# A four-layer graph network: weight folding placed in the edge rounds, a flag in two parts, the first sum begun on two groups of nodes, and the gates' last chunk ahead of node groups

## The diff under test

The weights are loaded from the 13th edge block on into free columns of the count matrix (before: after the rounds, into `wb`), and turned, folded and split in six steps, one in each of rounds 7 to 12 (TensorE `fold_step`, ScalarE `keep_fold`, all in bank 7). The flag is made in two parts: one on the lists, inside round 13, for the general path of the edge sums; one that also knows the largest degree, after the degree factors are under way, read by VectorE and ScalarE in the fourth chunk of the first sum. The scaling of node groups, their high and low parts, the widening of the first sets and the row products are interleaved, so that the first set needs two of seven groups; the last three row products stand inside the first chunk. Bias parts are split in chunk 1. In the gates, the node groups 3 and 4 and the first two groups turned back move behind the last chunk, one scaling goes from ScalarE to VectorE; near the end of the third layer the node groups 3 and 4, the scaling of group 2 and some statistics stand earlier, as does one widening on ScalarE.

```diff
+FLAG_FROM = 13
+RAW_FROM = 12
+FOLD_FROM = 7
+FOLD_STEPS = 6
...
# SyncE
+                if e == RAW_FROM:
+                    sp.dma_start(raw[0], p["L1_gnn_W_in"]).then_inc(s["raw_in"], 16)
+                    sp.dma_start(raw[1], p["L1_gnn_W_out"]).then_inc(s["raw_in"], 16)
+                    sp.dma_start(raw_ih, p["L1_gnn_w_ih"].rearrange("(g p) n -> p g n", g=3)).then_inc(s["raw_in"], 16)
+                    sp.dma_start(raw_hh, p["L1_gnn_w_hh"].rearrange("(g p) n -> p g n", g=3)).then_inc(s["raw_in"], 16)
...
# ScalarE
+                if 0 <= g - FOLD_FROM < FOLD_STEPS:
+                    keep_fold(g - FOLD_FROM)
...
-            for i, (g, n) in enumerate(GROUPS):
-                act.wait_ge(s["nodes_made"], i + 1)
-                nc.scalar.activation(f_hi[:, g:g + n, :], xn[:, g:g + n, :], ACT.Copy).then_inc(s["f_hi_made"], 1)
...
-            keep_row(0)
...
-            taken = flag_of(act)
+            high_nodes(0, 1)
+            keep_row(0)
+            high_nodes(2, 3)
+            widen_set(0, 0, 0, 1)
+            keep_row(1)
+            high_nodes(4)
+            keep_row(2, 3)
+            high_nodes(5, 6)
+            widen_set(0, 0, 0, 3)
+            keep_row(4, 5, 6)
...
-                if c == 6:
-                    scaled(1, 1)
-                if c == 7:
-                    scaled(1, 2)
-            nc.scalar.activation(small[:, 0:1], mean_w[:, :], ACT.Sqrt)
...
+            keep_back(1, 1)
+            scaled(1, 2)
             act.wait_ge(s["bu_made"], 1)
-            keep_back(1, 1)
             hidden(0, 0)
             keep_back(1, 2)
+            nc.scalar.activation(small[:, 0:1], mean_w[:, :], ACT.Sqrt)
             deviations(1, 1)
...
             high_part(2, 2)
+            widen_set(3, 0, 0, 1)
             deviations(2, 1)
             act.wait_ge(s["l2_y"], NC)
-            widen_set(3, 0, 0, 1)
...
# VectorE
-            dve.wait_ge(s["flag_made"], 1)
-            nc.vector.tensor_scalar(g_flag, bank[3][0:1, 0:1], 0.0, None, ALU.is_gt).then_inc(s["flag_made"], 1)
-            taken = flag_of(dve)
-            general_one_hots(dve, 0, taken, ...)
+            general_one_hots(dve, 0, bad_lists, ...)
...
+            scaled_nodes(0)
+            dve.wait_ge(s["flag_made"], 1)
+            nc.vector.tensor_scalar(g_flag, bank[3][0:1, 0:1], 0.0, None, ALU.is_gt).then_inc(s["flag_made"], 1)
+            scaled_nodes(1)
...
-            first_sets(0)
...
+            conv(0, 0, 0, 0)
+            low_nodes(0, 1)
+            scaled_nodes(2, 3)
+            low_nodes(2)
+            conv(0, 0, 0, 2)
+            low_nodes(3)
+            scaled_nodes(4)
+            low_nodes(4)
+            scaled_nodes(5, 6)
+            low_nodes(5, 6)
...
+                if c == 1:
+                    bias_parts()
+                if c == 3:
+                    flags.append(flag_of(dve))
...
+                if c == 6:
+                    scaled(1, 1)
...
# TensorE
+                if 0 <= g - FOLD_FROM < FOLD_STEPS:
+                    fold_step(g - FOLD_FROM)
+                if g == FLAG_FROM:
+                    pe.wait_ge(s["flag_part"], 1)
+                    pe.wait_ge(s["ea_kept"], g)
+                    mm(bank[5][0:1, 400:401], g_bad[:QL, :], mean_w[:QL, 0:1], start=True, stop=True).then_inc(s["flag_lists"], 1)
...
-            pe.wait_ge(s["raw_in"], 64)
-            for g in range(3):
-                n = 4 if g < 2 else 1
-                for i in range(n):
-                    last = nc.tensor.transpose(bank[g][:, i * D:(i + 1) * D], raw[:, 2 + 4 * g + i, :], ident[:, :])
-                last.then_inc(s["raw_t"], 1)
...
-            for i in range(6):
-                last = mm(bank[i // 4][:, i % 4 * D:(i % 4 + 1) * D], raw[:, i % 2, :], wt[f"wih{i}"], start=True, stop=True)
...
-            row(0, dis_part)
+            row(0, 1, 2, 3)
...
                 if c == 0:
+                    row(4, 5, 6)
+                if c == 1:
...
-                    if c in (2, 3, 4, 6, 7):
-                        k = (2, 3, 4, 6, 7).index(c)
-                        node_group(1, k, "gate_y", chunks_for[k])
+                    if c in (2, 3, 4):
+                        node_group(1, c - 2, "gate_y", chunks_for[c - 2])
...
-                    if c in (6, 7):
-                        back_group(1, c - 6)
+                    if c == NC - 1:
+                        back_group(1, 0)
+                        node_group(1, 3, "gate_y", chunks_for[3])
+                        back_group(1, 1)
...
             hidden1(0)
+            node_group(1, 4, "gate_y", chunks_for[4])
             back_group(1, 2)
```

More of the change, by code:

```diff
@@ L214, in gnn_program @@
         edge_rows = eaT[bias_rows, :].bitcast(BF16)[:, NP:2 * NP]
-        raw = wb[:, 0:11 * D].rearrange("p (w n) -> p w n", w=11)
+        raw_ih = counts_all[:, 19:22, RAW_AT:RAW_AT + 8 * D].bitcast(F32)
+        raw_hh = counts_all[:, 19:22, RAW_AT + 8 * D:RAW_AT + 12 * D].bitcast(F32)
+        raw = [late(18, 0, D), late(18, D, D)] + [late(19 + w // 2, w % 2 * D, D) for w in range(6)] + [late(19 + g, 2 * D, D) for g in range(3)]
         C_B1, C_B2, C_BIH, C_BHH, C_L2B1, C_L2B2, C_L2B3, C_L3B0, C_L3B1, C_U, C_L2BU = \
@@ L250, in gnn_program @@
         g_loaded = [sem(f"g_loaded{k}") for k in range(8)]
-        g_rounded = {k: sem(f"g_rounded{k}") for k in (1, 2, 3, 5, 6, 7)}
+        g_rounded, o_rounded = sem("g_rounded"), sem("o_rounded")
         g_rows_in = {k: sem(f"g_rows_in{k}") for k in (0, 1, 2, 3, 5, 6, 7)}
@@ L321, in gnn_program @@
         LOOKS = {(0, c): (2 * c, 2 * c + 1) for c in range(NC)}
-        LOOKS.update({(1, c): (2 * NC + 1 + c,) if c else (2 * NC, 2 * NC + 1) for c in range(NC - 1)})
-        LOOKS.update({(2, c): (3 * NC + 2 * c - 2, 3 * NC + 2 * c - 1) for c in range(1, 6)})
+        LOOKS.update({(1, c): (2 * NC + c - 1,) for c in range(1, NC - 1)})
+        LOOKS.update({(2, c): (3 * NC + 2 * c - 4, 3 * NC + 2 * c - 3) for c in range(1, NC - 1)})
         assert sum(len(a) for a in LOOKS.values()) == len(ALIKE)
@@ L611, in _ @@
             sp.wait_ge(s["ea_made"], NE)
[L612 to L620, removed]
+            with sp.If(flag_of_lists(sp)):
+                sp.wait_ge(s["a_kept"], 1)
                 sp.dma_start(deg_d.rearrange("(a n) -> a n", a=1), eaT[DE:DE + 1, :]).then_inc(s["deg_again"], 16)
@@ L801, in keep_xw, with keep_fold @@
                 nc.scalar.activation(xn[:, g:g + n, :], bank[7][:LO, 0:n * D].rearrange("p (h f) -> p h f", h=n), ACT.Copy).then_inc(s["xw_kept"], 1)
+            def keep_fold(i):
+                if i < 3:
+                    n = 4 if i < 2 else 1
+                    act.wait_ge(s["raw_t"], i + 1)
+                    last = nc.scalar.activation(wl1[:, (3 + 4 * i) * D:(3 + 4 * i + n) * D], bank[7][:, 0:n * D], ACT.Copy)
+                    if i == 2:
+                        nc.scalar.activation(cols[:, C_BF:C_BF + 3], bank[7][:, FOLD_AT:FOLD_AT + 3], ACT.Copy).then_inc(s["fold_kept"], 1)
+                    last.then_inc(s["raw_kept"], 1)
+                    return
+                act.wait_ge(s["fold_made"], i - 2)
+                if i == 3:
+                    nc.scalar.activation(bias_f, bank[7][bias_rows, 0:3 * D], ACT.Copy).then_inc(s["bias_kept"], 1)
+                else:
+                    g, n = ((0, 4), (4, 2))[i - 4]
+                    nc.scalar.activation(wl1[:, (3 + g) * D:(3 + g + n) * D], bank[7][:, 0:n * D], ACT.Copy).then_inc(s["fold_kept"], 1)
             act.wait_ge(s["starts_made"], 1)
@@ L907, in _ @@
             act.wait_ge(s["w_in"], 14 * 16)
-            taken = flag_of(act)
+            high_nodes(0, 1)
[8 more added lines that the diff above has]
+            keep_row(4, 5, 6)
             def hidden_state(c, done):
                 nc.scalar.activation(wa[:, chunk(c)], wb[:, chunk(c)], ACT.Relu, bias=cols[:, C_B1:C_B1 + 1]).then_inc(s[done], 1)
-            for c in range(NC):
+            for c in range(1, NC):
                 widen_set(0, c // 2, c % 2, 1)
-                if c:
-                    act.wait_ge(s["sum_kept"], c)
-                    hidden_state(c - 1, "fm_kept")
+                act.wait_ge(s["sum_kept"], c)
+                hidden_state(c - 1, "fm_kept")
                 widen_set(0, c // 2, c % 2, 3)
+                if c == 3:
+                    taken = flag_of(act)
             with act.If(taken):
-                act.wait_ge(s["g_kept"], 2)
+                act.wait_ge(s["g_kept"], 1)
                 for c in range(NC - 1):
@@ L1203, in _ @@
             dve.wait_ge(s["dve_w"], landed.next())
[L1205 to L1209, removed]
-            dve.wait_ge(s["flag_made"], 1)
-            nc.vector.tensor_scalar(g_flag, bank[3][0:1, 0:1], 0.0, None, ALU.is_gt).then_inc(s["flag_made"], 1)
-            taken = flag_of(dve)
-            general_one_hots(dve, 0, taken, lambda c: nc.vector.tensor_copy(eaT[0:DE + 1, chunk(c)], bank[c][0:DE + 1, 0:CH]))
-            with dve.If(taken):
```

(113 more changed lines are left out.)

124 lines of the change are left out of this document (64 added, 60 removed).

## The program it belongs to

```python
x = layernorm(x + gcn(x, W1, b1, W2, b2))        # two neighbour sums, scaled by 1/sqrt(degree)
x = layernorm(x + gated(x, W_in, W_out, w_ih, w_hh, ...))
x = layernorm(x + edge_mlp(x, edge_attr, u, w1, b1, w2, b2, w3, b3))
x = layernorm(x + sage(x, Ws0, Wn0, b0, Ws1, Wn1, b1))   # two neighbour sums

def gated(h):                                    # one step
    feat_in, feat_out = h @ W_in.T + b_in, h @ W_out.T + b_out
    a = concat(seg_mean(feat_in[src], dst), seg_mean(feat_out[dst], src))
    gi, gh = a @ w_ih.T + b_ih, h @ w_hh.T + b_hh
    r, z = sigmoid(i_r + h_r), sigmoid(i_z + h_z)
    return (1 - z) * tanh(i_n + r * h_n) + z * h
```

## Where the time went without the edit

| | us |
|---|---|
| median of 3 runs | 809.48 |
| lowest, highest | 809.37, 810.81 |
| profiled execution | 809.25 |
| span of its profile | 807.2 |
| TensorE matmuls busy in the span | 710.7 (88%) |
| VectorE busy | 580.3 (72%) |
| ScalarE busy | 331.4 (41%) |

### Profiler output for the unedited kernel

The page is one execution under the profiler, slowest core; times in us unless marked ns, Lnnn a source line. Parts: engine busy times, 40 slices in busy tenths (PEclk is TensorE's granted clock), DMA queues, the critical chain, the costliest instruction groups (busy, mean ns, idle before and its releaser), DMA issues.

```text
span 807.2 us, 18491 instructions
## 1 busy us (share of the span) xinstructions
PE 710.7 (88%) x7630; PEld 636.1 (79%) x7630; DVE 580.3 (72%) x878; ACT 331.4 (41%) x594; POOL 25.5 (3%) x44
## 2 busy tenths in 40 slices
PE   4477767888889999899979999979979999999994
PEld 2367767888879999899979996545549997799994
DVE  6999999999876877777777774766576543145654
ACT  0365555656653323422473323464343233332243
POOL 4600000000000000000000000000000000000000
PEclk9867899999979999999999999999999999999997
DMA  4455677777530000000000000000000000000001
GB/s 103 134 145 149 183 216 215 193 213 197 130 86 11 1 1 2 0 1 1 1 23 1 1 1 2 1 13 1 0 26 1 0 0 1 1 1 1 1 26 55
DMA packets 48320, 43.14 MB, mean 53 GB/s; under 512 B 25989, under 2 KB 30759, under 8 KB 48167
## 3 DMA queue, kind: packets, MB, share of 16 engines
q1 hardware_dynamic: 35660, 39.80, 17.8%
q10 hardware_dynamic: 11932, 0.81, 1.0%
q0 software_dynamic: 640, 1.29, 0.6%
HBM read 39.08 MB, written 2.00 MB: 51 GB/s over the span
## 4 chain that ended last, share of the span: by engine, by line
PE 73%; DVE 11%; issue 5%; SPq 5%; ACT 3%; DMA 2%; ACTq 0%; DVEq 0%
PE bank L1879 21%; PE bank L1880 21%; PE bank L1794 3%; PE bank L2110 3%; PE bank L1810 2%; DVE early L1153 2%; PE bank L2035 2%; PE bank L1798 2%; SPq L595 2%; PE bank L2118 2%; PE bank L1941 1%; DVE early L1158 1%; PE bank L2163 1%; PE bank L2162 1%; SPq L587 1%
## 5 line engine op out<-in xcount | busy, mean ns | idle before, releaser
L1879 PE MATMUL bank<-stage,f_hi 125*128 125x392 f32 x1000 | 350.7, 351 | 8.5 <-issue 5.1
L1880 PE MATMUL bank<-stage,f_lo 125*128 125x392 f32 x1000 | 343.8, 344 | 0.0
L1236 DVE CAST stage<-counts 125x2352 fp32r<-125x2352 uint8 x120 | 164.4, 1380 | 81.5 <-PE bank L1880 81.3
L1879 PEld LDWEIGHTS bank<-stage,f_hi 125*128 125x128 f32 x1000 | 191.0, 191 | 11.3 <-issue 7.3
L858 ACT ACTIVATE stage<-counts 125x1568 fp32r<-125x1568 uint8 x80 | 108.1, 1351 | 207.2 <-PE bank L1880 206.2
L1880 PEld LDWEIGHTS bank<-stage,f_lo 125*128 125x128 f32 x1000 | 190.8, 191 | 0.6
L1794 PE MATMUL bank<-early 128*128 128x125 bf16 x625 | 74.1, 236 | 32.1 <-issue 24.8
L814 ACT ACTIVATE counts<-bank 125x500 uint8<-125x500 f32 (+1 forms) x157 | 80.7, 597 | 42.2 <-PE bank L1798 39.3
L1794 PEld LDWEIGHTS bank<-early 128*128 128x128 bf16 x625 | 66.5, 108 | 35.1 <-issue 35.0
L1153 DVE TENSOR_TENSOR early<-tmp 128x5000 bf16<-128x5000 bf16 (+1 forms) x32 | 86.6, 2705 | 0.0
L1798 PE MATMUL bank<-early 128*128 128x75 bf16 x625 | 73.4, 214 | 1.5 <-issue 1.5
(11 more groups left out here) (256 smaller groups left out, 834.5 us busy)
## 6 DMA issues: line engine op xcount, KB each, us to landing
wb<-in_edge_attr SPq DMA_DIRECT2D x95, 256.0 KB, 3.2
rowb<-in_edge_attr SPq DMA_DIRECT2D x30, 256.0 KB, 3.1
wa<-in_x SPq DMA_DIRECT2D x12, 125.0 KB
out<-wl SPq DMA_DIRECT2D x6, 250.0 KB
tmp<-in_dst SPq DMA_DIRECT2D x63, 4.0 KB, 3.0
tmp<-in_dst ACTq DMA_DIRECT2D x62, 4.0 KB, 2.9
eaT<-eaT SPq DMA_DIRECT2D x1, 784.0 KB, 6.2
wb<-in_L_gnn_w_ih SPq DMA_DIRECT2D x1, 384.0 KB, 3.4
```

What stands on the lines that cost most here:

```text
L1236: nc.vector.tensor_copy(set_buffer(u, m), counts[:, SETS[u][0]:sum(SETS[u]), chunk(pair * 2 + off)]).then_inc(s["set_d_ready"], 1)
L1879: mm(bank[h][:, 0:CH], f_hi[:, first + k, :], rhs[:, k, :], start=(first + k == 0), stop=False)
L1880: last = mm(bank[h][:, 0:CH], f_lo[:, first + k, :], rhs[:, k, :], start=False, stop=(first + k == HI - 1))
```

## Measured

The kernel now needs 1.1% less time.

| | before | after |
|---|---|---|
| median, us | 809.43 (809.37 to 810.81, 4 runs) | 801.00 (800.09 to 801.27, 4 runs) |
| profiled execution, us | 809.25 | 800.09 |
| span of its profile, us | 807.2 | 798.3 |
| TensorE busy, us | 710.7 | 703.3 |

The ratio is 0.9885, with a 95% interval of 0.9867 to 0.9904: 8.4 us (1.2%) faster, where 12.4 were forecast. The time lies in the stated range.

A forecast was written before the change was run, and what follows sets the result against it. It took TensorE's folding and VectorE's chain to hold up the first sum, VectorE to bound the edge rounds, and a wait the gates: 809.5 - 7.5 - 5 - 1 + 1 = 797 us, range 792 to 804.

The forecast's parts named there:

- The rounds were forecast to pay at most about 1 us: Edge rounds, bounded by VectorE (6.00 us busy in 6, TensorE 4.17): folding there should cost at most about 1 us.
- the way to a slower kernel that was feared: Six rounds pay all the folding, 10.3 us, and the third layer starves by 5 us: about 812 us; slower 0.04.
- 1 us for the rounds and the flag together: The +1 us term of the sum, a loss for the rounds and the flag loads.
- The sum's first chunk was to give back 1 us: First sum: three row groups, 1.8 us, enter its first chunk beside a 1 us ScalarE wait; 8.5 us gain kept as 7.5.
- The start of the sum was forecast: First neighbour sum: starts at 231.5 us instead of 240.03, 8.5 us earlier, after four of seven row groups.
- four of seven groups as 2.5 of 4.29 us: Row products before the first sum: all seven took 4.29 us at full clock; four take 2.5, or 5 at the lower.
- the 7.5 forecast: Stretch before the first sum and its first chunk: 7.5 us gained, kept from 8.5 because ScalarE has much to do.
- The gates were to give 5 us: Gates: the 3.65 us TensorE wait before the last chunk and some 4 us at lower clock; new order gains 5 us.
- The end of the third layer was to give 1 us: Near the third layer's end: of a 2.49 us wait and the waits behind it, 1 us comes back.
- the feared starving of it by the held-back node groups: Third layer: held-back node groups starve it by another 5 us, part of the slower case of about 812 us; slower 0.04.

The follow-up runs named there:

- both moves: The changed kernel with the lists' flag read one round later, from bank 7, and the biases split after chunk 0's keeping: 792.46 us, ratio 0.9784.
- the bridge's old order: Against the kernel with flag and bias split both moved: old order between last round and first sum restored, folding kept in the rounds; 795.77 us, ratio 0.9835.

## Review

### Why the kernel came out 8.4 us faster and not 12.4

The change took 17.8 us away in four places and lost 8.9 in two, a wait of VectorE for the flag in one edge round (4.2) and a bias split in the way of the first sum (4.0 to 4.3); with those two taken out it took 792.46 us, less than the 797 forecast.

**The main cause of the gain.** Between the edge rounds and the first neighbour sum the kernel turned and folded the second layer's weights on TensorE, at the lower clock (granted 0.50), and the products that the sum needs stood behind that work in TensorE's queue. With the folding done in the rounds, the flag behind the degree factors, and the sum begun on two of seven node groups, the stretch from the last round's start to the sum's first product fell from 24.13 to 15.51 us. A kernel with the folding in the rounds and the old order in this stretch showed the split, counted to the comparison in the sum's second chunk: 6.4 us from the work moved (folding, reading of the flag, bias split; not told apart), 2.3 from the order.

**The rounds were forecast to pay at most about 1 us; the step that failed.** The folding itself cost them nothing: rounds stayed at 5.73 us, VectorE at 6.00 busy us in 6, so the way to a slower kernel that was feared, the rounds paying for the folding, did not come about. What the forecast overlooked is a wait that the change put into the engine that bounds the rounds. In round 14 VectorE waits 4.02 us for the flag of the lists, a product on TensorE, which is one round's edge work and a copy on ScalarE behind. The round took 9.91 us. Reading the flag one round later, and from a free bank, gave 797.04 us, 4 less. The forecast had 1 us for the rounds and the flag together; the flag cost 4.2. How long the wait is varies with the start of round 13's edge sums, which wait for the load of their data, and with a gap in the product itself (last section): 2.64, 3.47 and 4.02 us in three kernels whose code is the same there.

**The sum's first chunk was to give back 1 us; the sum gave back 4.3, in another place.** The start of the sum was forecast 15.6 us after the last round's start and came at 15.5. The products that spread the degree factors into rows (the row products) ran at the lower clock, which the forecast had allowed for; it took four of seven groups as 2.5 of 4.29 us, but they hold 48 of the 75 products, 2.75 us, and took 4.87. The three groups put into the first chunk, with 27 products, lengthened it by only 0.2 us. So up to chunk 1 (the second, as they are counted from 0) the gain is 8.5, against the 7.5 forecast. The miss is the split of the folded biases, 2.5 us of VectorE moved from ahead of the sum, where it hid behind the row products, into chunk 1. There VectorE's next widening of counts was already needed within 0.3 us (before: it ended at 263.8, and TensorE took that set at 264.1). The split delayed it, TensorE waited 2.27 us and then ran about 3.4 us at the lower clock. With the split moved to where VectorE idles, the first sum fell from 88.88 to 84.88 us. The Trainium skill, "PSUM — Partial Sum Buffer", section "Engine vs sequencer instructions", says that VectorE's queue is strict FIFO; by that rule an operation put ahead of the keeping delays everything behind it, and the trace agrees (the split ended at 260.34, the next product ran at 260.38, the keeping at 260.86, where the finished chunk leaves its bank, and the widening at 261.33).

**The gates were to give 5 us; they gave 4.35.** The mechanism was right. TensorE's 3.65 us wait for a scaled node group and the lower clock behind it went; a wait of 0.95 us for ScalarE, which loads a table for 1.28 us just before, stands in its place. With the old order put back there alone the wait of 3.66 us returned, the gates took 42.57 us instead of 38.22 and the kernel 804.39 us.

**The end of the third layer was to give 1 us; with the fourth sum's start it gave 2.3.** The third layer became 0.8 us shorter, so the feared starving of it by the held-back node groups did not come about. The stretch from the fourth sum's first product to the fifth sum's became 2.8 us shorter (109.29 instead of 112.06). Before, the fourth sum had waits of 0.72 and 1.18 us close together and a clock of 0.55 and 0.60 behind them; after, one of 1.13 us, and the clock stayed at 1.00. That this is the cause was not tested. Behind VectorE's last instruction, where the result is stored, 5.3 us became 6.6; all the other kernels with the change took 6.1 to 6.6 there, for which no cause was looked for.

**The second and third sum were not in the forecast; they gave 2.5 us.** The change also moved two comparisons of the count matrix with its transpose out of the second sum's first chunk, and with them a 1.80 us wait of TensorE went: the second sum became 4.3 us shorter, the third, which took two comparisons more, 1.8 longer. With the comparisons put back the wait returned, and the two sums took 2.3 us more.

Summed: forecast -7.5 -5 -1 +1 = -12.5; measured in the spans -8.62 -4.35 -2.29 -2.53 +4.58 +4.31 = -8.9. In the 4.58, 0.39 stands before the first round; that start varied from 25.86 to 26.64 us in kernels whose code is the same there, so it is not put down to the change. With the two losses taken out the kernel took 792.46 us. That the time lay in the range is in part luck: 3.8 us of gain that the forecast did not count (2.53 in the second and third sum, 1.29 around the fourth) stood against two losses that it did not see.

The clock took part in four of these terms. The Trainium skill, "TensorE: Matmul & The Clock Gate", section "What's actually happening", describes two levels, the lower one after idleness; the traces agree: the granted clock is 1.00 or 0.50 (a value between them is a stretch with both), and each fall told here (0.50 behind the 2.27 us wait, behind the 3.66 us wait) follows a stretch in which TensorE stood still. So a wait costs more than its length: with the 2.27 us wait gone the sum was 4.0 us shorter, and with the 3.65 us wait cut to 0.95 the gates were 4.35 shorter.

### What to carry to other kernels

When work is moved off a critical stretch, ask of every small piece moved with it (a flag, a bias split) which engine it lands on and whether that engine bounds its new place; its own duration is not the price, the wait of the next consumer is. If an engine must read a result of one that runs behind it, read it a round later than seems possible, and let the result stand in a bank that nothing else uses; here both were done at once and gave 4 us, and which of the two did it is not shown. An engine with 2 us of idle in each chunk can still have no slack ahead of the operation that the next chunk waits for; put extra work directly before the place where the trace shows the idle.

### What the runs showed that was not expected

- Between the two weight loads of the flag's fp32 product TensorE stood 1.64, 1.64, 1.34, 2.67 and 2.67 us in five kernels (the change, the bias move, the old gates, the flag move, the old places of the comparisons), 0.18 in the kernel with both moves, and not at all in the one with the bridge's old order. The profile names no releaser ("issue"). What it is stays open.
- The fall of the clock at the second sum's start, in which TensorE had stood still for 2.9 us, does not always last as long. With the gates' order of before it held to about 330, against a start at 323.79; with both moves to about 319, against a start at 316.12. The first comparison came 17.49 us after the sum's start in one and 16.00 in the other. With the flag moved alone and with the bridge's old order it came at 17.48, as in the first; after the change and with the biases moved alone at 16.02 and 16.21, as in the second. Windows of the first:

```profile
325.00:327.00 2.00, 2.00 (x8) 2.00 (x7) 1.65 (x2) 0.15 (x1) 0.00 (x0) 0.50 0.00 0
327.00:329.00 2.00, 2.00 (x8) 2.00 (x7) 0.00 (x0) 0.00 (x0) 0.00 (x0) 0.50 0.00 0
329.00:331.00 2.00, 2.00 (x13) 2.00 (x12) 0.00 (x0) 0.00 (x0) 0.00 (x0) 0.74 0.00 0
```

and of the kernel with both moves:

```profile
317.00:319.00 2.00, 2.00 (x8) 2.00 (x7) 1.99 (x3) 0.42 (x1) 0.00 (x0) 0.50 0.00 0
319.00:321.00 2.00, 2.00 (x13) 2.00 (x12) 0.00 (x0) 0.00 (x0) 0.00 (x0) 0.98 0.00 0
```

This alone moves a time by 1.5 us with no change in the stretch, so single spans that differ by 2 us decide nothing here unless the place of the difference is shown.
